# Feed-forward part: x work for pairs of tiles, hidden row padded, one subtraction moved to GpSimd

### What does this kernel compute?

```python
def fp4_quant_dequant(x):                     # blocks of 16
    xb = x.reshape(shape[:-1] + (shape[-1] // BLOCK, BLOCK))
    scale = jnp.max(jnp.abs(xb), axis=-1, keepdims=True) / 6.0
    scale = jnp.maximum(scale, jnp.float32(1e-12))
    xn = xb / scale
    idx = jnp.searchsorted(_MID, jnp.abs(xn))
    q = _GRID[idx] * jnp.sign(xn) * scale
    return q.reshape(shape)

def fp4_linear(x, w):
    return jnp.einsum('bsk,nk->bsn', fp4_quant_dequant(x), fp4_quant_dequant(w))

x = x + attention(layernorm(x))               # ends in ctx @ W_out + b_out
gate = fp4_linear(layernorm(x), w_gate)       # 256 -> 704
y = fp4_linear(layernorm(x), w_up)
x = x + fp4_linear(_silu(gate) * y, w_down)   # 704 -> 256
```

### What does the change do?

The x work is done for two tiles at once: the tiles for the residual, the normalised row and its FP4 forms are 512 columns wide, and one VectorE instruction works on both tiles wherever the tile's own mean and deviation aren't needed. The loads bring two tiles, the square root is taken once per pair, and psO holds both projections. The hidden row is padded from 704 to 768 columns with zeros, so that its last transpose, copy and matmul are 128 wide like the others and ScalarE copies the last two blocks in one instruction. The rounding's last subtraction of the hidden row is done by GpSimd, ahead of its scaling; tmp and bits get two buffers. The hardware loop is gone: all 32 steps are written out, with VectorE's order given by two strings, one for odd and one for even steps. The output addition of a tile is done one step later, the projection is two steps further ahead, and xqT has four buffers.

```diff
+    HW = FT * P
...
-        cx = sb("ctx_in", [P, 2, HG, P])
-        xr = sb("x_res", [P, 2, D])
-        x1 = sb("x1", [P, 4, D])
+        cx = sb("ctx_in", [P, 2, 2, HG, P])
+        xr = sb("x_res", [P, 2, 2 * D])
+        x1 = sb("x1", [P, 4, 2 * D])
         st = sb("f_st", [P, 2, 6])
-        mv = sb("f_mv", [P, 2, 2])
-        sd = sb("f_sd", [P, 2, 2])
-        xn = sb("f_xn", [P, 2, D])
-        xtmp = sb("f_x_tmp", [P, D])
-        xbits = sb("f_x_bits", [P, D])
-        tmp = sb("f_tmp", [P, FFN])
-        bits = sb("f_bits", [P, FFN])
-        xsc = sb("f_x_scale", [P, 2, D // QBLK])
+        mv = sb("f_mv", [P, 2, 2, 2])
+        sd = sb("f_sd", [P, 2, 2, 2])
+        xn = sb("f_xn", [P, 2 * D])
+        xtmp = sb("f_x_tmp", [P, 2 * D])
+        xbits = sb("f_x_bits", [P, 2 * D])
+        tmp = sb("f_tmp", [P, 2, FFN])
+        bits = sb("f_bits", [P, 2, FFN])
+        xsc = sb("f_x_scale", [P, 2, 2 * D // QBLK])
         hsc = sb("f_h_scale", [P, 2, FFN // QBLK])
         hin = sb("f_h_inv", [P, FFN // QBLK])
-        xq = sb("f_xq", [P, 2, D])
-        xqT = sb("f_xqT", [P, 2, 2, P])
+        xq = sb("f_xq", [P, 2, 2 * D])
+        xqT = sb("f_xqT", [P, 4, 2, P])
         sg = sb("f_silu", [P, 2, FFN])
         hs = sb("f_h_grid", [P, 2, FFN])
-        hq = sb("f_hq", [P, 2, FFN])
+        hq = sb("f_hq", [P, 2, HW])
         hqT = sb("f_hqT", [P, 2, FT, P])
         yo = sb("f_y", [P, 2, D])
-        psO = ctx.enter_context(nc.psum_tensor("psO", [P, NQ], F32))
+        psO = ctx.enter_context(nc.psum_tensor("psO", [P, 2 * D], F32))
...
-        DVE_ORDER = "HXHXHXHXHHHXXHXXHXXXXXXXXHY"
...
-        def pipeline(eng, step):
-            step(0, 0, 3, False)
-            with eng.Fori(0, NT // 4 - 1) as i:
-                for r in range(1, 5):
-                    step(4 * i + r, r % 4, 3, True)
-            for n in range(NT - 3, NT):
-                step(n, n % 4, NT - 1 - n, True)
+        NP = NT // 2
+        FIRST_X, LAST_X = 13, 6
+        ODD, EVEN = "HYXHXXHXXHXHHHHXXHXXXXX", "HYXHXHXHXHXHXHHH"
+        assert ODD.count("X") == FIRST_X and EVEN.count("X") == LAST_X and ODD.count("H") == EVEN.count("H") == 9
...
         @block.gpsimd
         def _(pool):
-            def scale_hidden(n, k):
+            nc.gpsimd.memset(hq[:, :, FFN:HW], 0.0).then_inc(hq_zero, 1)
+            for n in range(NT):
+                k = n % 2
                 pool.wait_ge(hs_ready, n + 1)
-                nc.gpsimd.tensor_tensor(hq[:, k].rearrange("p (b k) -> p b k", k=QBLK), hs[:, k].rearrange("p (b k) -> p b k", k=QBLK),
+                if n > 1:
+                    pool.wait_ge(hT_ready, n - 1)
+                nc.gpsimd.tensor_sub(hs[:, k], tmp[:, k], bits[:, k]).then_inc(h_pool, 1)
+                pool.wait_ge(h_pool, n + 1)
+                nc.gpsimd.tensor_tensor(hq[:, k, 0:FFN].rearrange("p (b k) -> p b k", k=QBLK), hs[:, k].rearrange("p (b k) -> p b k", k=QBLK),
                                         hsc[:, k, :, None].broadcast_to([P, FFN // QBLK, QBLK]), ALU.mult).then_inc(hq_ready, 1)
-            def step(n, r, left, some):
-                scale_hidden(n, r % 2)
-            pipeline(pool, step)
...
+            def load(p):
+                k = p % 2
+                if p >= 2:
+                    wait_alone(sp, passed, x1_ready, p - 1)
+                sp.dma_start(cx[:, k].rearrange("p m g t -> p m (g t)"),
+                             dr.ctx[2 * p:2 * p + 2].rearrange("m p g t -> p m (g t)")).then_inc(c_in[k], 16)
+                sp.dma_start(xr[:, k].rearrange("p (m d) -> p m d", m=2),
+                             xf[2 * p * P:(2 * p + 2) * P, :].rearrange("(m p) d -> p m d", m=2)).then_inc(r_in[k], 16)
...
+            def turn_h(m):
                 pe.wait_ge(hq_ready, m + 1)
+                if m:
+                    pe.wait_ge(hT_copied, m)
                 for f in range(FT):
-                    w = P if f < FT - 1 else FLAST
-                    if f == 4 and behind_x:
-                        pe.wait_ge(xT_copied, m + 4)
-                    ins = t.transpose(psH[0:w, f // 4, (f % 4) * P:(f % 4 + 1) * P], hq[:, k, f * P:f * P + w], c.ident[:])
+                    if f == 4 and m + 2 < NT:
+                        pe.wait_ge(xT_copied, m + 3)
+                    ins = t.transpose(psH[:, f // 4, (f % 4) * P:(f % 4 + 1) * P], hq[:, m % 2, f * P:(f + 1) * P], c.ident[:])
                 ins.then_inc(hT_ready, 1)
-            def down(m, k):
+            def down(m):
                 pe.wait_ge(hT_copied, m + 1)
-                pe.wait_ge(y_ready, m + 1)
+                if m:
+                    pe.wait_ge(y_ready, m)
                 for f in range(FT):
-                    w = P if f < FT - 1 else FLAST
-                    ins = t.matmul(psD[:, 0:D], hqT[0:w, k, f, :], wd[0:w, f, :], start=(f == 0), stop=(f == FT - 1))
+                    ins = t.matmul(psD[:, 0:D], hqT[:, m % 2, f, :], wd[:, f, :], start=(f == 0), stop=(f == FT - 1))
                 ins.then_inc(d_ready, 1)
...
+            pe.wait_ge(hq_zero, 1)
+            project(0)
+            project(1)
+            project(2)
+            project(3)
+            turn_x(0)
+            gate_up(0)
+            turn_x(1)
+            project(4)
+            for n in range(NT):
+                if n + 1 < NT:
+                    gate_up(n + 1)
+                if n:
+                    down(n - 1)
+                if n + 5 < NT:
+                    project(n + 5)
+                if n + 2 < NT:
+                    turn_x(n + 2)
+                turn_h(n)
+            down(NT - 1)
...
-            def deviation(m, k):
-                act.wait_ge(var_ready, m + 1)
-                a.activation(sd[:, k, 0:1], mv[:, k, 1:2], ACT.Sqrt).then_inc(std_ready, 1)
-            def turned_x(m, k):
+            def deviation(p):
+                act.wait_ge(var_ready, p + 1)
+                a.activation(sd[:, p % 2, :, 0], mv[:, p % 2, :, 1], ACT.Sqrt).then_inc(std_ready, 1)
+            def turned_x(m):
                 act.wait_ge(xT_ready, m + 1)
-                a.copy(xqT[:, k].rearrange("p c t -> p (c t)"), psH[:, 1, D:2 * D]).then_inc(xT_copied, 1)
-            def turned_h(m, k):
+                if m > 3:
+                    act.wait_ge(gu_ready, m - 3)
+                a.copy(xqT[:, m % 4].rearrange("p c t -> p (c t)"), psH[:, 1, D:2 * D]).then_inc(xT_copied, 1)
+            def turned_h(m):
+                k = m % 2
                 act.wait_ge(hT_ready, m + 1)
+                if m > 1:
+                    act.wait_ge(d_ready, m - 1)
                 a.copy(hqT[:, k, 0:4].rearrange("p c t -> p (c t)"), psH[:, 0, :])
-                a.copy(hqT[:, k, 4], psH[:, 1, 0:P])
-                a.copy(hqT[0:FLAST, k, 5], psH[0:FLAST, 1, P:2 * P]).then_inc(hT_copied, 1)
-            def gated(m, k):
+                a.copy(hqT[:, k, 4:FT].rearrange("p c t -> p (c t)"), psH[:, 1, 0:2 * P]).then_inc(hT_copied, 1)
...
-            pipeline(act, step)
+                if m > 1:
+                    act.wait_ge(hs_ready, m - 1)
+                a.activation(sg[:, m % 2].rearrange("p (h w) -> p h w", h=2), psG[:, 0:2, 0:GU], ACT.Silu).then_inc(silu_ready, 1)
+            deviation(0)
+            turned_x(0)
+            deviation(1)
+            gated(0)
+            turned_x(1)
+            for n in range(NT):
+                if n % 2 and (n + 3) // 2 < NP:
+                    deviation((n + 3) // 2)
+                if n + 1 < NT:
+                    gated(n + 1)
+                if n + 2 < NT:
+                    turned_x(n + 2)
+                turned_h(n)
         @block.vector
         def _(dve):
             v = nc.vector
-            X_LINKS, H_LINKS = 13, 8
+            X_LINKS, H_LINKS = 16, 7
...
-            def x_ops(m, r, loaded, again):
...
+            def x_ops(p):
+                k = p % 2
+                ch = Chain(dve, x_dve, p * X_LINKS)
+                nb = 2 * D // QBLK
+                dve.wait_ge(r_in[k], 16 * (p // 2 + 1))
+                dve.wait_ge(o_ready, 2 * p + 2)
+                v.tensor_add(x1[:, p % 4], psO[:], xr[:, k]).then_inc(x1_ready, 1)
+                yield
+                dve.wait_ge(x1_ready, p + 1)
+                ch.mark(v.bn_stats(st[:, 0], x1[:, p % 4, 0:D]))
+                yield
+                ch.mark(v.bn_stats(st[:, 1], x1[:, p % 4, D:2 * D]))
                 yield
                 ch.hold()
-                dve.sem_inc(passed, 1)
-                ch.mark(v.bn_aggr(mv[:, k], st[:, k]))
+                ch.mark(v.bn_aggr(mv[:, k, 0], st[:, 0]))
+                yield
+                ch.mark(v.bn_aggr(mv[:, k, 1], st[:, 1]))
                 yield
                 ch.hold()
-                v.tensor_scalar(mv[:, k, 1:2], mv[:, k, 1:2], EPS, None, ALU.add).then_inc(var_ready, 1)
-                yield
-                dve.wait_ge(std_ready, m + 1)
-                if again:
-                    dve.wait_ge(xq_ready, m)
```

(146 more changed lines are left out.)

23 lines of the change are left out of this document (5 added, 18 removed).

### What does the profiler show before the change?

The page is one execution under the profiler, slowest core; times in us unless marked ns, Lnnn a source line. Parts: engine busy times, 40 slices in busy tenths (PEclk is TensorE's granted clock), DMA queues, the critical chain, the costliest instruction groups (busy, mean ns, idle before and its releaser), DMA issues. The chain is left out here.

```text
span 2324.9 us, 53033 instructions
## 1 busy us (share of the span) xinstructions
PE 2227.5 (96%) x21292; PEld 1164.9 (50%) x21292; DVE 1894.0 (81%) x3617; ACT 1437.4 (62%) x2720; POOL 600.0 (26%) x355
## 2 busy tenths in 40 slices
PE   6989999999999999999999999999999987999997
PEld 3514455554444444444555544444444435666665
DVE  5787888888888888888888888888888806999996
ACT  3406767667777676777677677777676762444442
POOL 5502222233332222222222333322222220111111
PEclk9959999999999999999999999999999998999998
DMA  5733433332333333433333332333333301111110
GB/s 156 195 104 90 132 97 95 99 99 86 94 95 98 106 107 104 114 93 95 96 100 95 95 99 86 95 94 95 109 98 93 99 18 45 48 47 45 45 45 21
DMA packets 275682, 210.68 MB, mean 91 GB/s; under 512 B 17058, under 2 KB 266628, under 8 KB 275332
## 3 DMA queue, kind: packets, MB, share of 16 engines
q1 hardware_dynamic: 274308, 203.37, 31.9%
q0 software_dynamic: 1152, 4.19, 0.6%
HBM read 113.35 MB, written 93.34 MB: 89 GB/s over the span
## 5 line engine op out<-in xcount | busy, mean ns | idle before, releaser
L1117 DVE TENSOR_REDUCE amax<-psA 128x1 f32<-128x512 f32 x2048 | 1296.4, 683 | 224.7 <-PE psA L826 212.3
L1084 ACT ACTIVATE probs<-psS 128x512 f32<-128x512 f32 x1792 | 942.0, 612 | 346.1 <-PE psS L934 341.7
L826 PE MATMUL psA<-keys,queries 96*128 96x512 bf16 x2048 | 737.8, 390 | 2.0 <-DVE amax L1117 1.9
L934 PE MATMUL psS<-queries,keys 102*128 102x512 bf16 (+7 forms) x2176 | 586.1, 342 | 1.0 <-issue 0.3
L848 PE MATMUL psC<-probs,vals 128*32 128x512 f32 (+7 forms) x4352 | 477.2, 524 | 3.3 <-ACT probs L1084 1.9
L784 POOL TENSOR_TENSOR band_probs<-band_probs,side 128x2048 f32<-128x2048 f32 x64 | 289.0, 4540 | 497.7 <-PE psC L946 497.7
L826 PEld LDWEIGHTS psA<-keys,queries 96*128 96x128 bf16 x2048 | 192.2, 98 | 335.9 <-DVE amax L1117 224.0
L934 PEld LDWEIGHTS psS<-queries,keys 102*128 102x128 bf16 (+1 forms) x2176 | 203.0, 97 | 219.1 <-ACT probs L1084 44.7
L1079 ACT ACTIVATE band_probs<-psS 128x512 f32<-128x512 f32 x256 | 153.5, 600 | 127.9 <-PE psS L923 127.7
L848 PEld LDWEIGHTS psC<-probs,vals 128*32 128x32 f32 (+1 forms) x4352 | 92.3, 102 | 192.0 <-ACT probs L1084 101.2
L1063 ACT COPY rel_scores<-psS 128x512 f32<-128x512 f32 x256 | 139.0, 606 | 42.8 <-PE psS L836 42.8
(11 more groups left out here) (161 smaller groups left out, 2014.6 us busy)
## 6 DMA issues: line engine op xcount, KB each, us to landing
rel_skew<-rel_scores SPq DMA_DIRECT2D x32, 2048.0 KB, 9.1
rel_near<-rel_skew SPq DMA_DIRECT2D x64, 1024.0 KB, 8.0
keys<-k_ring SPq DMA_DIRECT2D x48, 256.0 KB, 5.7
queries<-q_parts SPq DMA_DIRECT2D x192, 64.0 KB, 2.4
ctx_d<-rden SPq DMA_DIRECT2D x32, 256.0 KB, 2.3
ctx_in<-ctx_d SPq DMA_DIRECT2D x32, 256.0 KB, 2.7
q_parts<-parts SPq DMA_DIRECT2D x16, 384.0 KB, 3.0
k_ring<-parts SPq DMA_DIRECT2D x12, 384.0 KB, 3.3
```

What stands on the lines that cost most here:

```text
L826: t.matmul(small("M", m, n), qs[0:NR, qb, h, u * P:(u + 1) * P], keys[0:NR, par, h, c0:c0 + NQ], start=True, stop=True).then_inc(small_rea ...
L934: ins = t.matmul(bank[:, o:o + k], keys[0:nr, par, h, c0:c0 + P], qs[0:nr, qb, h, q0:q0 + k], start=True, stop=True, skip_group_check=True)
L1084: ins = a.activation(probs[:, n % 4, half], src, ACT.Exp)
L1117: v.reduce_max(amax[:, pair, k:k + 1], small("M", m, n), AX.X).then_inc(small_taken, 1)
```

### How fast was the old version?

| what | value |
|---|---|
| time, median of 3 runs | 2325.42 us (2324.62 to 2328.54) |
| span of the profiled execution | 2324.9 us |
| feed-forward part | from about 1930 us to the end |
| TensorE busy, 2000 to 2200 us | 184.5 of 200 us |
| VectorE busy, 2000 to 2200 us | 186.2 of 200 us |
| ScalarE busy, 2000 to 2200 us | 84.85 of 200 us |
| GpSimd busy, 2000 to 2200 us | 23.6 of 200 us |
| granted TensorE clock, 2000 to 2200 us | 1.00 |

### Faster or slower?

Change in run time: -1.3%.

| | before | changed |
|---|---|---|
| median, us | 2326.98 (4 runs) | 2295.70 (2292.97 to 2298.39, 4 runs) |
| ratio, 95% interval | | 0.9867 (0.9853 to 0.9881) |
| span of the profiled execution (its own time) | 2324.9 | 2296.7 (2298.39) |
| last attention store to the end, in the profiles | 408.4 | 382.6 |

The account below looks back on a forecast made before the run. VectorE bounds the feed-forward tile at 11.45 us before, TensorE at about 10.4 us after. 1.05 us for about 29 tiles saves 30 us, less some 3 us for the ends and 2 us overlap: 2300 us, 8 in 10 between 2289 and 2316.

Parts of the forecast that it names:

- The limit moves from VectorE to TensorE: Feed-forward tile: VectorE sets 11.45 us before; it comes down to about 9.6 us and TensorE limits at about 10.4 us.
- TensorE's 10.4 us: TensorE's feed-forward tile: 9.94 us up to the transposes of x, about 0.4 us for those; its work unchanged.
- The subtraction's move: The hidden row's last subtraction leaves VectorE for GpSimd, taking 0.88 us per tile off VectorE.
- VectorE's paired tile: VectorE's feed-forward work per tile after pairing and without the last subtraction: about 9.6 us, down from 11.45 us.
- The estimate of the fixed cost: VectorE operations cost about 160 ns fixed; merging thirteen per pair saves 2.0 us per pair, 1.0 us per tile.
- GpSimd's cost: GpSimd's subtraction costs 1387 ns like its scaling, lengthening the way to the hidden row's transposes by 0.5 us.
- two tiles in flight: Feed-forward pipeline: two tiles in flight should hide the 0.5 us that GpSimd's subtraction adds ahead of the transposes.
- The rival mechanism: VectorE stands still while GpSimd works: tile 12.4 us, time 2356 us; no own chance given, any slowdown 0.07.
- The ends: Paired start (8 us of x work instead of 5, 13 further operations) and longer last chain give back some 3 us.
- imperfect overlap: Feed-forward tiles: engines not overlapping perfectly give back 2 us in all from the 30 us saved.

### Why was the prediction right, and which terms were not?

The forecast was 2300 us (2289 to 2316): VectorE, which set a tile of 11.45 us, is relieved by 1.9 us, and TensorE then limits the tile at 10.4 us. The measured time was 2295.7 us, 0.9867 of before.

- **The limit moves from VectorE to TensorE: shown.** With half of the down matmuls left out, 1.3 us of TensorE's work per tile, the kernel before kept its tile in the middle of the part (11.46 us, from the 5th to the 25th tile), and the changed one went from 10.36 to 10.00 us; the times fell by 5 and 16 us. The change itself took the tile from 11.46 to 10.36 us.
- **The main cause is pairing, with the loop written out.** Alone, without padding and without GpSimd's subtraction, it takes 2302.0 us, 0.9890 of before: 24.5 of the 31 us. The 512-wide operation takes 692 ns where two of 256 take 852, and VectorE's busy time per tile falls from 10.66 to 9.78 us. This kernel also has the deeper pipeline (projection further ahead, output addition later). What loop and pipeline give without the pairing wasn't tried; from 2000 to 2240 us VectorE's waits in the kernel before, at the loop's turns and ahead of the output addition, were 6.0 us, 0.29 us a tile.
- **TensorE's 10.4 us came out partly by luck.** The forecast took TensorE's work as unchanged and allowed 2 us in all for its waits. Two things that it left out were of nearly the same size. The padding took 0.40 us off: beside the 64-row weights TensorE's loads paused twice for 0.33 us, which the trace before had shown. Waits put 0.47 us back: 0.33 us a tile for GpSimd and 0.14 us for ScalarE's copy, 10.8 us in 240. Undoing the padding cost the changed kernel 10 us; in the kernel before the padding alone gave 2 us and left the middle tile as it was. It pays only once TensorE is the limit.
- **The subtraction's move gains nothing.** The forecast counted it as 0.88 us of VectorE's relief. With it back on VectorE and all else kept the kernel took 2291.7 us, if anything less. The step that failed is VectorE's paired tile, put at 9.6 us without the subtraction, so 10.5 us with it; measured, the whole tile with it is 10.17 us, and VectorE waits 0.24 us of that for TensorE. The estimate of the fixed cost was about right: 1.0 us of work saved per tile, 0.91 us of busy time measured. What it left out is idle time. Of VectorE's tile before, 0.29 us were waits, for the output addition and at the loop's turns, and 0.50 us pauses between operations (some eleven of about 0.04 us, before an operation that needs the one before it). With pairing those waits are gone and the pauses are 0.18 us. Whether fewer operations, or the loop and the order of work, removed them isn't separated.
- **GpSimd's cost was sized too small.** The subtraction takes 1.73 us, not 1.39, and delays the row's transposes; from 2000 to 2240 us TensorE waited 7.6 us for GpSimd ahead of those transposes, against 0.4 us at most with the subtraction on VectorE. The forecast held this to be hidden by two tiles in flight. It costs 0.19 us in the middle tile.
- **The rival mechanism, VectorE standing still beside GpSimd, is real.** It was put aside because one product ran beside the scaling at its usual 0.89 us. That product had an input in PSUM. Operations of other kinds do wait: two 32-column ones took 0.82 and 1.04 us instead of 0.19 and 0.12, 1.5 us per pair. Where VectorE is the limit, this decides: the subtraction given to GpSimd in the kernel before, and nothing else, made it 43 us slower (2367.6 us). With the same subtraction placed where no such operation follows it was still 20 us slower (2344.8 us), because the later row made ScalarE's square root late and VectorE waited 1.0 us for it in each tile. In the changed kernel VectorE has slack for the 1.5 us per pair: even with them it waits 15.9 of 240 us for TensorE's projection.
- **The ends cost more than the 3 us forecast.** In the profiles the first scaled row came 6.4 us later and the tail was 0.8 us shorter. The other kernels with a paired start have their first row 49.1 to 50.9 us behind attention, against 44.9 us before, so 4 to 6 us are the paired start's. Doing the first four tiles one by one got 4.4 us of it back. The tiles' larger gain (31.4 us against the 28 that the forecast had left after imperfect overlap) covered this.

### What carries over to other kernels?

Leave part of the suspected engine's work out, before and after: two runs say which engine limits each. A part that gives nothing alone (the padding) may pay once another part has moved the limit, so undo the parts one by one in the new kernel as well. When work goes to GpSimd, look at what VectorE does in the microseconds after, by kind of operation and by where its inputs lie; an operation that ran unharmed proves that kind only.

### What did the runs show of the hardware?

- A small operation with one input (tensor_scalar) of 16 to 44 columns, from SBUF to SBUF, ends just behind the GpSimd instruction that started before it: it took 1.58, 1.30, 1.04 and 0.82 us, instead of 0.12 to 0.19. A 256-column one took 1.36 instead of 0.29 us. A product with both inputs in SBUF took 2.05 us instead of 0.69. In the other direction GpSimd's scaling took 1.66 instead of 1.39 us behind a product that had started 0.02 us ahead of it.
- Beside GpSimd, reductions (0.88 us), reciprocals (0.35 us) and products with an input in PSUM (0.88 us) kept their length.
- GpSimd's subtraction of two full rows of 704 takes 1.67 us in the last tile, where VectorE has only an addition from PSUM beside it; the product with a scale repeated over 16 columns takes 1.39 us.
- One 64-row block among 128-row ones costs TensorE's weight loads 0.33 us ahead of it and 0.33 us behind, and 0.40 us a tile net: 10.56 against 10.17 us between two kernels that differ in the padding alone.
